# Two of the sigmoids of a four-layer graph network taken from ScalarE's sigmoid table

## The edit

The silu's sigmoid and the output's sigmoid become one `Sigmoid` pass each (the silu's in its two halves, the output's for both graphs of a pair at once, on one tile `zf_all`). ACT visits the sigmoid table set once an iteration: it loads the set, does the two silu halves and the output pass, and loads the exp and ln set again. The four clamps on DVE go. The place of ACT's visit is behind `et_evac(1, 0)`; POOL's first `final_out` moves behind `normalise(1)` and `normalise(2)`, so both stand ahead of the silu products. The sigmoid of the gate in the first layer stays as it was.

```diff
-        zf = [sb(f"zf{i}", [P, HALVES, D]) for i in range(2)]
+        zf_all = sb("zf_all", [P, R, D])
+        zf = [zf_all[:, HALVES * i:HALVES * i + HALVES, :] for i in range(2)]
...
             def silu_block(t, b):
-                pool.wait_ge(l_sig.semaphore, l_sig.at(t, 5 + b // 2))
+                pool.wait_ge(l_sig.semaphore, l_sig.at(t, 1 + b // 2))
...
             def final_out(pair, g, q):
-                pool.wait_ge(f_s.semaphore, f_s.at(pair, 3 * g + 3))
+                pool.wait_ge(f_s.semaphore, f_s.at(pair))
...
                 if heads:
                     normalise(t - 2, 0)
-                if tail:
-                    final_out(t - 3, 0, 1 - p)
                 if heads:
                     normalise(t - 2, 1)
                     normalise(t - 2, 2)
+                if tail:
+                    final_out(t - 3, 0, 1 - p)
                 if tail:
                     final_out(t - 3, 1, 1 - p)
...
-            def silu_exp(t, i):
-                act.wait_ge(l_cl.semaphore, l_cl.at(t, i + 1))
-                act.activation(half(i), half(i), ACT.Exp, scale=-1.0).then_inc(l_sig.semaphore, 1)
...
+            def silu_sigmoid(t):
+                for i in range(2):
+                    act.wait_ge(l_hid.semaphore, l_hid.at(t, 2 * i + 2))
+                    act.activation(half(sq, i), half(hid, i), ACT.Sigmoid).then_inc(l_sig.semaphore, 1)
+
+            def final_sigmoid(pair):
+                flat = zf_all[:, :, :].rearrange("p r d -> p (r d)")
+                act.wait_ge(f_z.semaphore, f_z.at(pair))
+                act.activation(flat, flat, ACT.Sigmoid).then_inc(f_s.semaphore, 1)
+
+            def sigmoids(t):
+
+                act.preload_act_table_set("sigmoid_and_others")
+                silu_sigmoid(t)
+                if t >= 2:
+                    final_sigmoid(t - 2)
+                act.preload_act_table_set("natural_log_exp_and_others")
+
+            def last_sigmoids(pair):
+
+                if pair >= PAIRS - 2:
+                    act.preload_act_table_set("sigmoid_and_others")
+                    final_sigmoid(pair)
+                    if pair < PAIRS - 1:
+                        act.preload_act_table_set("natural_log_exp_and_others")
...
-                if tail:
-                    final_sigmoid(t - 3, 0)
                 if heads:
                     exp(t - 2, 0, 2)
...
-                if late:
-                    silu_exp(t - 1, 0)
                 if heads:
                     et_evac(t - 2, 0, 0)
                 if tail:
-                    final_sigmoid(t - 3, 1)
+                    last_sigmoids(t - 3)
                 if heads:
                     et_evac(t - 2, 0, 1)
                 if known == 0:
                     prepare_rows(0)
-                if late:
-                    silu_exp(t - 1, 1)
                 if heads:
                     et_evac(t - 2, 1, 0)
                 if late:
-                    silu_ln(t - 1, 0)
-                    silu_ln(t - 1, 1)
-                    silu_sig(t - 1, 0)
+                    sigmoids(t - 1)
                 if heads:
                     exp(t - 2, 3, 0)
                     et_evac(t - 2, 1, 1)
-                if late:
-                    silu_sig(t - 1, 1)
...
-            def silu_clamp(t, i):
-                dve.wait_ge(l_hid.semaphore, l_hid.at(t, 2 * i + 2))
-                dve.tensor_scalar(sq[:, 2 * i:2 * i + 2, :], hid[:, 2 * i:2 * i + 2, :], FLOOR, None,
-                                  ALU.max).then_inc(l_cl.semaphore, 1)
...
             def final_in(pair, g, q):
...
+                if due(f_res.at(pair - 1)):
+                    dve.wait_ge(f_res.semaphore, f_res.at(pair - 1, g + 1))
...
-            def final_clamp(pair, g):
-                flat = zf[g][:, :, :].rearrange("p r d -> p (r d)")
-                dve.wait_ge(f_z.semaphore, f_z.at(pair, g + 1))
-                dve.tensor_scalar(flat, flat, FLOOR, None, ALU.max).then_inc(f_c.semaphore, 1)
...
-                if tail:
-                    final_clamp(t - 3, 0)
...
-                    silu_clamp(t - 1, 0)
...
-                if tail:
-                    final_clamp(t - 3, 1)
...
-                if late:
-                    silu_clamp(t - 1, 1)
```

More of the change, by code:

```diff
@@ L268, in four_layer_gnn_kernel @@
         l_rms = signal("l_rms", 2)
-        l_cl = signal("l_cl", 2)
-        l_sig = signal("l_sig", 6)
+        l_sig = signal("l_sig", 2)
         l_act = signal("l_act", 4)
@@ L296, in four_layer_gnn_kernel @@
         f_z = signal("f_z", 2)
-        f_c = signal("f_c", 2)
-        f_s = signal("f_s", 6)
+        f_s = signal("f_s")
         f_res = signal("f_res", 2)
@@ L620, in rms, with half @@
                 act.activation(rms_b[:, :], rms_b[:, :], ACT.Exp, scale=-0.5).then_inc(l_rms.semaphore, 1)
-            def half(i):
-                return sq[:, 2 * i:2 * i + 2, :].rearrange("p b n -> p (b n)")
-            def silu_exp(t, i):
-                act.wait_ge(l_cl.semaphore, l_cl.at(t, i + 1))
-                act.activation(half(i), half(i), ACT.Exp, scale=-1.0).then_inc(l_sig.semaphore, 1)
[L629 to L635, removed]
+            def half(tile, i):
+                return tile[:, 2 * i:2 * i + 2, :].rearrange("p b n -> p (b n)")
+            def silu_sigmoid(t):
[18 more added lines that the diff above has]
+                        act.preload_act_table_set("natural_log_exp_and_others")
             def features_high(t):
@@ L676, in et_evac @@
                     .then_inc(h_et.semaphore, 1)
-            def final_sigmoid(pair, g):
-                flat = zf[g][:, :, :].rearrange("p r d -> p (r d)")
[L680 to L685, removed]
             def body(t, p, known):
```

## What the kernel has to compute

```python
# third layer (GIN)
h = jnp.einsum('bnd,dh->bnh', agg, W1) + b1
h = jax.nn.silu(_rmsnorm(h, rms_weight))
out = jnp.einsum('bnh,hd->bnd', h, W2) + b2
...
# fourth layer (attention)
out = attn @ feat_proj
out = out.transpose(0, 2, 1, 3).reshape(bs, n, HEADS * dim)
out = out @ fp_w + fp_b + feats
return jax.nn.sigmoid(out)
...
x = x + _L3_gnn_ref(h, adj, ...)
```

## Where the time went without the edit

| | |
|---|---|
| time, median of 3 | 971.07 us (970.41 to 971.64) |
| the profiled execution: its own time, its span | 972.47 us, 970.7 us |
| PE busy | 932.3 us (96%) |
| DVE busy | 859.0 us (88%) |
| ACT busy | 812.1 us (84%) |
| POOL busy | 636.0 us (66%) |
| chain that ended last, by engine | DVE 48%, PE 33%, issue 10%, ACT 4%, POOL 3% |

### Profiler output for the unedited kernel

How to read it: one execution, slowest core, us unless ns; L and a number is a source line. 1 busy time by engine, 2 the same in 40 slices (tenths; PEclk the granted TensorE clock), 3 DMA queues, 4 the chain that set the end, 5 groups by cost and what they waited for, 6 DMA issues and landing times.

```text
span 970.7 us, 21141 instructions
## 1 busy us (share of the span) xinstructions
PE 932.3 (96%) x6556; PEld 794.5 (82%) x6556; DVE 859.0 (88%) x3554; ACT 812.1 (84%) x2289; POOL 636.0 (66%) x968
## 2 busy tenths in 40 slices
PE   6999999999999999999999999999999999999897
PEld 5887778888888878888888878887888878888786
DVE  4656799999999999999999999999999999988673
ACT  2444578898989899898989899898989899888796
POOL 0124266777677676777677676777677676785654
PEclk9799999999999999999999999999999999999999
DMA  4101010010101010000101010000001010000000
GB/s 113 33 1 33 2 34 3 18 28 19 28 13 34 2 46 2 17 29 19 29 13 33 3 45 2 18 28 19 29 12 35 2 45 2 7 7 8 6 13 11
DMA packets 31853, 20.43 MB, mean 21 GB/s; under 512 B 4346, under 2 KB 31485, under 8 KB 31742
## 3 DMA queue, kind: packets, MB, share of 16 engines
q1 hardware_dynamic: 29310, 17.39, 6.3%
q10 hardware_dynamic: 2432, 1.71, 0.6%
HBM read 14.50 MB, written 4.19 MB: 19 GB/s over the span
## 4 chain that ended last, share of the span: by engine, by line
DVE 48%; PE 33%; issue 10%; ACT 4%; POOL 3%; DMA 0%; SPq 0%; POOLq 0%; DVEq 0%; ACTq 0%
PE ps_e L1343 11%; PE ps_l L1343 10%; DVE S L1155 9%; DVE S L1167 8%; DVE hid L1085 4%; PE ps_o L1574 4%; DVE st_e L922 4%; DVE xn_e L933 3%; PE ps_t L1559 3%; DVE mix L972 2%; DVE h_e L933 2%; DVE mv_e L927 2%; DVE y_e L1034 1%; DVE nm L1165 1%; PE ps_l L1511 1%
## 5 line engine op out<-in xcount | busy, mean ns | idle before, releaser
L466 POOL TENSOR_SCALAR S<-S,rc 128x256 f32<-128x256 f32 x512 | 308.2, 619 | 0.0
L1574 PEld LDWEIGHTS ps_o<-G,ET 128*128 128x128 f32 x2048 | 250.3, 192 | 21.0 <-issue 13.4
L1574 PE MATMUL ps_o<-G,ET 128*128 128x128 f32 x2048 | 262.8, 275 | 0.7 <-ACT ET L675 0.5
L665 ACT ACTIVATE S<-S,nm 128x256 f32<-128x256 f32 x512 | 254.1, 500 | 2.0 <-DVE S L1167 1.9
L1155 DVE CUSTOM_DVE_ANT_0 S<-ps_s,M 128x256 f32<-128x256 f32 x512 | 185.8, 417 | 0.2 <-issue 0.2
L675 ACT ACTIVATE ET<-ps_t 128x512 f32<-128x512 f32 x256 | 149.6, 586 | 21.3 <-PE ps_o L1574 11.6
L1167 DVE SCALAR_TENSOR_TENSOR S<-S 128x1024 f32<-128x1024 f32 x128 | 161.9, 1266 | 0.0
L1559 PE MATMUL ps_t<-ident,S 128*128 128x128 f32 x1024 | 148.8, 273 | 4.4 <-ACT ET L675 3.7
L463 POOL TENSOR_TENSOR fence_pool<-fence_pool 128x1 f32<-128x1 f32 x128 | 40.7, 318 | 166.5 <-DVE rc L1172 165.2
L1559 PEld LDWEIGHTS ps_t<-ident,S 128*128 128x128 f32 x1024 | 119.9, 141 | 31.5 <-issue 25.6
L445 POOL TENSOR_TENSOR hid<-hid,sq 128x512 f32<-128x512 f32 x64 | 88.3, 1410 | 29.6 <-ACT sq L635 29.6
(11 more groups left out here) (173 smaller groups left out, 1950.7 us busy)
## 6 DMA issues: line engine op xcount, KB each, us to landing
A<-in_adj_dram SPq DMA_DIRECT2D x16, 512.0 KB, 4.0
x_in<-in_x_dram SPq DMA_DIRECT2D x16, 256.0 KB, 2.8
out_dram<-res SPq DMA_DIRECT2D x32, 128.0 KB, 1.8
key_rows<-qk_cols SPq DMA_DIRECT2D x48, 8.0 KB
hid<-in_L_gnn_fc_w_dram ACTq DMA_DIRECT2D x1, 512.0 KB, 6.2
sq<-in_L_gnn_fp_w_dram ACTq DMA_DIRECT2D x1, 512.0 KB, 7.4
w_sb<-in_L_gnn_W_dram ACTq DMA_DIRECT2D x2, 256.0 KB, 8.3
xn_l<-in_L_gnn_W_self_dram ACTq DMA_DIRECT2D x1, 64.0 KB, 2.5
```

Source lines behind the costliest of these rows:

```text
L466: last = pool.tensor_scalar(row, row, rc[u % SB][:, k:k + 1], 1.0, ALU.mult, ALU.mult)
L665: ins = act.activation(row, row, ACT.Exp, bias=nm[u % SB][:, k:k + 1], scale=-1.0, accum_out=sm[u % SB][:, k:k + 1])
L1574: last = pe.matmul(ps_o[:, (HALVES * g + i) * D:(HALVES * g + i + 1) * D], ET[j][:, m, i * P:(i + 1) * P], G[q][:, HALVES * g + m, h, :], ...
```

## Measured

Change in run time: +1.7%.

The kernel after takes 987.61 us (median of 4 runs, 986.04 to 992.22), the kernel before 971.36 us beside it: ratio 1.0174, 95% interval 1.0135 to 1.0212. It is slower by 16 us, with less work on every engine but PE. The profiled execution took 986.31 us, its span is 984.4 us.

What follows compares the result with a forecast made beforehand. PE and DVE, both running almost without a break over the steady pairs, were taken to bound the kernel. DVE's 31 us saved less 22 us of PE waits gave about 9 us less, near 963 us, range 948 to 981 us.

Steps and rivals of the forecast that it cites:

- DVE's 31 us comes through: On DVE: four clamps a pair go, 1.9 us together; the 31 us over 16 pairs come through as PE's waits fall.
- 1.4 us a pair that PE waits at the down projection, 22 us: At PE's down projection: later silu products make PE wait some 1.4 us a pair, 22 us in all, against the saving.
- the sum: Start of POOL's silu products: ET copy at 520.87 us plus ACT's passes, load and output adds gives 526.9 instead of 524.38 us.
- The table loads were priced only as delay of the products: On ACT: two table loads of 1.28 us in a 5.3 us block; one, as 1.3 us, enters the products' start.
- The step to a slower end: PE sets the pace: DVE's saving gives about 1 us a pair, later products cost 1.7; about 982 us; chance of slower 0.36.

## Afterwards

### Why the prediction was wrong

The main cause of the measured 16 us is two costs of about 16.5 us each against a saving of about 17 us. The first: the output's sigmoid now ends late, in ScalarE's one visit between two table loads, and two queues hand that lateness on to PE. SyncE issues the next pair's adjacency load behind the output stores, and POOL makes the silu products behind the output adds. With the load put ahead of the stores and the products ahead of the adds, and nothing else, the kernel took 971.12 us instead of 987.61 us, no more than before. The second is the table loads themselves: taken out alone (an exp pass of the same length for each sigmoid), with both queues as in the change, they brought the time to 971.35 us. With neither cost present it took 954.68 us, 17.3 us under the kernel before (971.97 us beside it). There the output adds stand behind the products, which they do not in the kernel before; what that order is worth by itself was not measured, so the 17.3 us may not be the saving of the sigmoids alone. The forecast added minus 31 us and plus 22 us; the runs give minus 17.3, plus 16.4 and plus 16.5 us.

- **"DVE's 31 us comes through" failed.** The 31 us were the recorded times of 64 clamps. DVE's busy time fell by 16.3 us only. In the trace before a clamp is recorded with 0.67 us and the next instruction starts 0.58 us after the clamp's start, so recorded times overlap; some of the rest went into other DVE groups, the leaky relu (+3.0 us) first:

```profile
513.92 0.67 DVE L1078 TENSOR_SCALAR sq<-hid 128x1024 f32<-128x1024 f32 x1
514.50 0.75 DVE L1085 SCALAR_TENSOR_TENSOR hid<-ps_l,b_scaled,rms_b 128x512 f32<-128x512 f32 x1
```

With the load ahead of the stores, the products ahead of the output adds and no table loads, DVE's busy time was 17.7 us less and the time 17.3 us less, little more than half of the term. That the one gives the other is argued from their sizes and not shown: ScalarE's busy time was 85.6 us less in that run too, and the clamps were not taken out alone. In the change as made nothing of the gain was left at the end.
- **"1.4 us a pair that PE waits at the down projection, 22 us" had nearly the right size and the right late pass, at the wrong place.** The silu products start 5.9 us behind the ET copy (528.05 and 522.17 us), as the sum had it (6.0 us). But PE meets another wait first: 1.3 to 1.8 us for the adjacency, 18.2 us in 12 pairs. With the load moved ahead of the stores alone, PE waited 1.54 us at the down projection instead, and the time was 984.12 us. The forecast followed POOL's queue behind the late adds, but not SyncE's, where the load stands behind the stores.
- **The table loads were priced only as delay of the products: failed.** The sum took the first load into the products' start and the second for nothing; no wait behind the visit on ScalarE itself stood in it. With the load and the products put first the chain runs through both loads into the next ET copy and exps, and taking the loads out brought 16.4 us. Which of a visit's two loads costs more was not measured apart.
- **The step to a slower end** (PE sets the pace, so little of DVE's saving reaches the end: 982 us) came nearer than the forecast, in part by luck. Its 1 us a pair of saving is about the 17.3 us found (1.1 us a pair over 16 pairs). Its 1.7 us a pair for later products, 27 us, stood in for two other costs of 33 us together. Whether PE's pace bounds the saving is not shown: with both costs out of the way PE was busy 97% and had 51% of the chain.

The Trainium skill, ScalarE: Activation LUTs, section What ACT_TABLE_LOAD costs, gives about 1,283 ns for the load and about 1,380 ns more for a drain, 2.66 us for each switch. The trace after agrees with the load (1,283 ns) and shows no drain of that length: the ET copy ends at 522.77 us, the load runs from 522.78 to 524.06 us, and the sigmoid starts at 524.08 us. By this measurement the switch took 1.31 us.

The Trainium skill, ScalarE: Activation LUTs, section Table sets: the hidden batching unit, advises batching activation calls by set. One visit per pair does that; this case shows its other side: the output's sigmoid, whose input was written by 518.62 us, starts at 525.99 us, behind the first load and the two silu passes.

### What to carry to other kernels

When work is gathered into one visit, follow each result that comes later down every queue that hands it on, the DMA issue queue included: a load that needs nothing of a late store still waits if it stands behind it. Two waits that end close together, here 0.6 us apart, must be mended together: the load ahead of the stores brought 3.5 us, the products ahead of the output adds alone, which put the stores and the load behind the products, lost 65 us, and both brought 16.5 us. Recorded durations overlap, so their sum is not what a removed instruction is worth: the clamps' 31 us took 16 to 18 us from DVE's busy time.

### What the runs showed of the hardware

Table loads of ScalarE start some 0.02 us behind the instruction before them (0.3 us idle ahead of 16 loads) and take 1.28 us each, but the 35 added ones (45 us) cost only 16 us of the time. After PE had been idle for 6 us, its granted clock was 0.70 over the next 5.7 us and the down projection took 5.13 us; in the kernel after, where the waits for the load were up to 1.8 us, the clock stayed at 1.00 from 200 to 814 us. In the last iterations of that kernel PE waited 3.69 us up to 913.34 us and 0.85 us up to 917.25 us; the granted clock was 0.50 from 915 to 920 us, the lower of the two levels, and the down projection took 5.52 us.
